# Two-layer transformer kernel: routing weights spread by DMA and applied on GpSimd, linear attention in another order

### What is the reference?

```python
# experts: scores -> 4 of 8 groups -> 8 experts; weights normalised into combine[token, expert]
def body(acc, expert):
    wg, wu, wd, w = expert
    h = silu(flat @ wg.T) * (flat @ wu.T)
    return acc + w[:, None] * (h @ wd.T), None
out, _ = scan(body, zeros_like(flat), (expert_gate, expert_up, expert_down, combine.T))
out = out + silu(flat @ shared_gate_w.T) * (flat @ shared_up_w.T) @ shared_down_w.T

# linear attention
q, k, v = split(x @ Wqkv + bqkv, 3)
q = q - q.mean(2); k = k - k.mean(2)
q2 = l2norm(q*q / (sum(q*q) + 1e-7), axis=-1)
k2 = l2norm(k*k / (sum(k*k) + 1e-7), axis=-2)
t2 = einsum('bnc,bcd->bnd', q2, einsum('bnc,bnd->bcd', k2, v)) / sqrt(N)
return (v + t2) @ Wln + bln
```

### What was edited?

In the experts the normalised weights are transposed in full float32, copied to SBUF, written to a DRAM tensor of 32 rows and read back by two transfers for each pair, each of which repeats one expert's row on 64 partitions. GpSimd multiplies by these rows; the matmul that spread them goes, as do the selection matrix and the split of the weights in two parts. The subtraction for the low part goes to VectorE for even pairs and the first twelve, and stays on GpSimd for the other 28. The first weighing is meant for six pairs behind the first projection (before: four), and the matmuls back down follow by four pairs (before: three). The shared expert's product goes straight to where its copy went. In linear attention the normalising of steps 2 and 3 goes from VectorE to ScalarE (scale and an offset that VectorE works out), statistics are taken one step earlier, reading of a step comes ahead of the next transpose, and the slots' second batch is normalised inside linear attention, ahead of the last output.

```diff
-    AHEAD = 4
-    SU, AW, HL = AHEAD + 1, 3, 4
+    AHEAD, LAG = 6, 4
+    SU, AW, HL, WB = AHEAD + 1, 3, 4, 4
...
-    sel = tmp("sel", [P, EP, P], F32R)
+    ct = tmp("ct", [E, 2, N2])
+    wbc = tmp("wbc", [P, WB, N2])
+    ct_rows = nc.dram_tensor("ct_rows", (STEPS, E, N2), F32, kind="Internal").ap()
...
-        return max(min(i - 3, weighed(i - 2)), -1)
+        return max(min(i - LAG, weighed(i - LAG + 1)), -1)
...
+    def on_vector(n):
+
+        return n % 2 == 0 or n < 2 * AHEAD
...
+    def low(eng, v, n):
+
+        eng.wait_ge(s["aw_hi"], n + 1)
+        need(eng, s["down"], n - HL + 1)
+        v.tensor_tensor(aw_lo[:, n % HL, :], aw[:, n % AW, :], aw_hi[:, n % HL, :].bitcast(F32),
+                        ALU.subtract).then_inc(s["lo_dve" if on_vector(n) else "lo_pool"], 1)
...
             linear.sync(sp)
+            for q in range(STEPS):
+                sp.wait_ge(s["ct"], q + 1)
+                sp.dma_start(ct_rows[q], ct[:, q % 2, :]).then_inc(s["rows"], 16)
+                sp.wait_ge(s["rows"], 16 * (q + 1))
+                for p in range(EP):
+                    m = EP * q + p
+                    need(sp, s["aw"], m - WB + 1)
+                    for e in range(2):
+                        sp.dma_start(wbc[e * I:(e + 1) * I, m % WB, :],
+                                     ct_rows[q, 2 * p + e:2 * p + e + 1, :].to_broadcast([I, N2])).then_inc(s[f"wb{m % WB}"], 16)
...
+            def weigh(n):
+
+                q, p = divmod(n, NP)
+                m = EP * q + p
+                low_done(pool, n - AW)
+                pool.wait_ge(s["su"], n + 1)
+                pool.wait_ge(s[f"wb{m % WB}"], 32 * (m // WB + 1))
+                nc.gpsimd.tensor_tensor(aw[:, n % AW, :], su[:, n % SU, :], wbc[:, m % WB, :], ALU.mult).then_inc(s["aw"], 1)
...
-            for n in range(PAIRS):
+            for n in range(PAIRS + 1):
                 q, p = divmod(n, NP)
-                if p == 0 and q + 1 < STEPS:
+                if p == 2 and q + 1 < STEPS:
                     norm_pool_rstd(nc, pool, s, "n", NT, T, N, q + 1)
                 if p == 11 and q == STEPS - 1:
                     norm_pool_rstd(nc, pool, s, "f", NT, T, N, 1)
-                low(n)
+                if n < PAIRS and p < EP:
+                    weigh(n)
+                if n > 0 and not on_vector(n - 1):
+                    low(pool, nc.gpsimd, n - 1)
...
-                for m in weigh_at(n):
-                    weigh(m)
                 q, p = divmod(n, NP)
                 if q + 1 < STEPS:
-                    route(q + 1, spot(q, p))
+                    route(q + 1, p)
+                for m in weigh_at(n - 2):
+                    if on_vector(m):
+                        low(dve, nc.vector, m)
...
-            def weights(n):
-
-                q, p = divmod(n, NP)
-                if p < EP:
-                    if p == 0:
-                        pe.wait_ge(s["ct"], q + 1)
-                    need(pe, s["aw"], n - 1 if p >= 2 else n - 2)
-                    nc.tensor.matmul(w_ps[p % 2][:, :], sel[:, p, :], ct2[:, q % 2, :], start=True, stop=True).then_inc(s["wb"], 1)
...
+    def vector_offsets(dve, q):
+        dve.wait_ge(s["n_rstd"], q)
+        nc.vector.scalar_tensor_tensor(nmr[:, :], N["mv"][:, 0:NT, 0], -1.0, N["rstd"][:, 0:NT], ALU.mult, ALU.mult).then_inc(s["nmr"], 1)
...
     def vector(dve):
+        vector_stats(dve, 2)
         vector_shifted(dve, 0)
+        vector_offsets(dve, 2)
         for q in range(1, STEPS):
-            if q + 1 < STEPS:
-                vector_stats(dve, q + 1)
             vector_kernel_norm(dve, q - 1)
-            if q == STEPS - 1:
+            if q >= 2:
+                vector_output(dve, q - 2)
+            vector_kernel(dve, q - 1)
+            if q + 2 <= STEPS:
+                dve.wait_ge(s["n_h0"], NT * (q + 1))
+            if q + 2 < STEPS:
+                vector_stats(dve, q + 2)
+            elif q + 2 == STEPS:
                 L.slots.vector_stats(dve)
-            vector_kernel(dve, q - 1)
-            if q + 1 < STEPS:
-                vector_apply(dve, q + 1)
             else:
                 dve.wait_ge(s["ht_ps"], STEPS)
                 L.slots.vector_apply(dve)
+                L.slots.vector_next_stats(dve)
             vector_scaled(dve, q)
+            if q + 2 < STEPS:
+                vector_offsets(dve, q + 2)
             vector_query_sums(dve, q - 1)
             vector_shifted(dve, q)
-            if q == STEPS - 1:
-                L.slots.vector_sums(dve, 0)
-            vector_output(dve, q - 1)
+        L.slots.vector_sums(dve, 0)
+        vector_kernel_norm(dve, STEPS - 1)
         L.slots.vector_norms(dve, 0)
-        vector_kernel_norm(dve, STEPS - 1)
         L.slots.vector_tokens(dve, 0)
         vector_kernel(dve, STEPS - 1)
         L.slots.vector_low(dve, 0)
+        vector_output(dve, STEPS - 2)
+        L.slots.vector_next_apply(dve)
+        L.slots.vector_token_maxima(dve, 0)
         vector_query_sums(dve, STEPS - 1)
-        L.slots.vector_token_maxima(dve, 0)
         L.slots.vector_slot_maxima(dve, 0)
         vector_output(dve, STEPS - 1)
...
+    def scalar_apply(act, q):
+        act.wait_ge(s["nmr"], q - 1)
+        act.wait_ge(s["ht_ps"], q)
+        for t, x in enumerate(tokens(q)):
+            nc.scalar.activation(h0[:, t, :], x, ACT.Identity, scale=N["rstd"][:, t:t + 1],
+                                 bias=nmr[:, t:t + 1]).then_inc(s["n_h0"], 1)
...
     def scalar(act):
         scalar_front(act, 1)
         for q in range(1, STEPS):
+            if q + 1 < STEPS:
+                scalar_apply(act, q + 1)
             scalar_keys(act, q)
-            if q == STEPS - 1:
+            if q + 1 < STEPS:
+                scalar_front(act, q + 1)
+            else:
                 L.slots.scalar_tokens(act, 0)
             scalar_queries(act, q)
...
             tensor_keys(pe, q)
+            tensor_read(pe, q - 1)
             if q + 1 < STEPS:
                 tensor_transposed(pe, q + 1)
             else:
                 L.slots.tensor_transposed(pe, 0)
-            tensor_read(pe, q - 1)
...
         L.slots.tensor_tokens(pe, 0)
-        tensor_read(pe, STEPS - 1)
         L.slots.tensor_token_logits(pe, 0, 0)
         L.slots.tensor_token_logits(pe, 0, 1)
+        tensor_read(pe, STEPS - 1)
         L.slots.tensor_slot_logits(pe, 0)
```

More of the change, by code:

```diff
@@ L153, in network @@
             T["sg"] = sb("sg", [P, 2, N2])
-            T["su"] = sb("su", [P, 5, N2])
+            T["su"] = sb("su", [P, 7, N2])
             T["aw"] = sb("aw", [P, 3, N2])
@@ L886, in experts @@
     u_ps = [banks["c"][:, i, :] for i in range(2)]
-    w_ps = [banks["a"][:, i, :] for i in range(2)]
     y_ps, o_ps = banks["y"], banks["o"]
+    out_ps = [banks["a"][:, 0, :]] * (STEPS - 1) + [banks["o"][:, :]]
     s = sems("e", [c + "_" + n for c in "nf" for n in NORM_SEMS] +
              ["ht_ps", "ht", "hi", "lo", "lg", "score", "fill", "gsum", "best", "seek", "left", "gmask", "masked", "top", "rest",
-              "w", "total", "tmax", "inv", "cw", "c_hi", "c_lo", "ct_ps", "ct", "sel", "below", "wb", "g", "u", "silu", "su", "aw",
-              "aw_hi", "aw_lo", "down", "yts", "o", "o_free"], own)
+              "w", "total", "inv", "cw", "ct_ps", "ct", "rows", "g", "u", "silu", "su", "aw",
+              "aw_hi", "lo_dve", "lo_pool", "down", "yts", "o", "o_free"] + [f"wb{k}" for k in range(WB)], own)
     linear.experts, linear.pairs, linear.steps = s, PAIRS, STEPS
@@ L907, in down_at, with routed, low_done @@
         return range(lowered(i - 1) + 1, lowered(i) + 1)
-    def spot(q, p):
-        return p - 2 if q == 0 and p < 16 else p
+    def routed(n):
+        q, p = divmod(n, NP)
+        return EP * q + min(p + 1, EP)
+    def on_vector(n):
+        return n % 2 == 0 or n < 2 * AHEAD
+    def low_done(eng, n):
+        if n < 0:
+            return
+        own_lows = [m for m in range(n + 1) if on_vector(m) == on_vector(n)]
+        eng.wait_ge(s["lo_dve" if on_vector(n) else "lo_pool"], len(own_lows))
+    def low(eng, v, n):
[3 more added lines that the diff above has]
+                        ALU.subtract).then_inc(s["lo_dve" if on_vector(n) else "lo_pool"], 1)
     TAIL = 6
@@ L984, in route @@
                     dve.wait_ge(s["top"], NT * (n + 1))
-                if p == 12:
+                if p == 11:
                     for t in range(NT):
@@ L990, in route @@
                                                    masked[:, :, :].rearrange("p t e -> p (t e)"), ALU.is_lt, ALU.mult).then_inc(s["w"], 1)
-                if p == 13:
+                if p == 12:
                     dve.wait_ge(s["w"], n + 1)
@@ L1009, in gated @@
                 dve.wait_ge(s["u"], n + 1)
-                need(dve, s["aw"], n - SU + 1)
-                nc.vector.tensor_tensor(su[:, n % SU, :], sg[:, n % 2, :], u_ps[n % 2][:, :], ALU.mult).then_inc(s["su"], 1)
-            def weigh(n):
-                q, p = divmod(n, NP)
```

(116 more changed lines are left out.)

26 lines of the change are left out of this document (7 added, 19 removed).

### Where does the old version spend its time?

One profiled execution on the slowest core, in us unless ns is written; L12 is line 12 of the kernel. 1 busy time (PEld: TensorE's weight loads), 2 busy tenths in 40 slices (PEclk: granted clock), 3 DMA queues, 4 the chain that ended last, 5 costly groups with the idle time before them and its releaser, 6 DMA issues. The chain is left out here.

```text
span 579.6 us, 8898 instructions
## 1 busy us (share of the span) xinstructions
PE 509.3 (88%) x3044; PEld 401.7 (69%) x3044; DVE 394.0 (68%) x1045; ACT 308.2 (53%) x510; POOL 167.8 (29%) x182
## 2 busy tenths in 40 slices
PE   4697999999986899789999999997858999999984
PEld 4365666766654678568778788686747888888873
DVE  6878788888794766886886866676555545556521
ACT  2685677777774356457556554532323445564440
POOL 5212222222212274364554556523110110101000
PEclk9999999999998799999999999996867999999998
DMA  3532122221300000000000000000000000000020
GB/s 101 155 105 80 49 78 74 85 84 52 126 1 20 0 2 0 1 0 2 1 1 1 1 1 2 0 1 1 1 0 1 1 1 0 0 2 1 1 64 9
DMA packets 14045, 15.98 MB, mean 28 GB/s; under 512 B 2442, under 2 KB 12212, under 8 KB 14004
## 3 DMA queue, kind: packets, MB, share of 16 engines
q1 hardware_dynamic: 13620, 15.14, 8.3%
q10 hardware_dynamic: 384, 0.33, 0.2%
HBM read 8.10 MB, written 1.06 MB: 16 GB/s over the span
## 5 line engine op out<-in xcount | busy, mean ns | idle before, releaser
L928 POOL TENSOR_TENSOR aw_lo<-aw,aw_hi 128x512 fp32r<-128x512 f32 x68 | 88.5, 1309 | 69.5 <-ACT aw_hi L1096 69.3
L497 DVE TENSOR_REDUCE a_mx<-a_ring 128x2 f32<-128x512 f32 x128 | 85.3, 684 | 24.1 <-PE a_ring L706 23.5
L588 ACT ACTIVATE a_pt<-a_st 128x512 f32<-128x512 f32 x128 | 74.1, 596 | 31.9 <-PE a_st L732 30.3
L1011 DVE TENSOR_TENSOR su<-sg,t_c 128x512 f32<-128x512 f32 x68 | 46.5, 684 | 35.3 <-PE t_c L1164 21.1
L706 PE MATMUL a_ring<-a_kblk,a_qs 96*128 96x512 f32 x128 | 63.8, 505 | 5.4 <-DMA a_kblk<-a_qk_lo 2.3
L1091 ACT ACTIVATE sg<-t_b 128x512 f32<-128x512 f32 x68 | 40.4, 594 | 51.6 <-PE t_b L1164 51.4
L732 PE MATMUL a_st<-a_qs,a_kblk 128*128 128x256 f32 x256 | 55.4, 301 | 4.7 <-ACT a_qs L580 2.4
L732 PEld LDWEIGHTS a_st<-a_qs,a_kblk 128*128 128x128 f32 x256 | 47.2, 196 | 17.0 <-ACT a_pt L588 7.6
L1096 ACT ACTIVATE aw_hi<-aw 128x512 fp32r<-128x512 f32 x68 | 42.4, 627 | 25.9 <-DVE aw L1020 25.2
L1020 DVE TENSOR_TENSOR aw<-su,t_a 128x512 f32<-128x512 f32 x64 | 44.0, 688 | 8.2 <-POOL aw_lo L928 1.5
L706 PEld LDWEIGHTS a_ring<-a_kblk,a_qs 96*128 96x128 f32 x128 | 25.9, 204 | 26.3 <-DVE a_mx L497 15.2
(11 more groups left out here) (296 smaller groups left out, 1171.4 us busy)
## 6 DMA issues: line engine op xcount, KB each, us to landing
a_qs<-a_qk_hi SPq DMA_DIRECT2D x16, 128.0 KB
a_kblk<-a_qk_hi SPq DMA_DIRECT2D x60, 32.0 KB
a_raw<-in_gu_dram SPq DMA_DIRECT2D x2, 576.0 KB, 3.7
a_qs<-a_qk_lo SPq DMA_DIRECT2D x8, 128.0 KB
a_wmod<-in_gu_dram SPq DMA_DIRECT2D x2, 512.0 KB, 3.5
a_kblk<-a_qk_lo SPq DMA_DIRECT2D x30, 32.0 KB
out_dram<-x SPq DMA_DIRECT2D x1, 896.0 KB, 4.6
x<-in_L_attn_q_dram SPq DMA_DIRECT2D x1, 768.0 KB, 4.4
```

The source lines that it names most:

```text
L497: nc.vector.tensor_reduce(mx[:, qt, g, 2 * ip:2 * ip + 2], ring[k % 2][:, :, :], AX.X, ALU.max).then_inc(s["max"], 1)
L588: nc.scalar.activation(pt[:, g % 2, nt, 2 * ip:2 * ip + 2, :], st[k % 2][:, :, :], ACT.Exp, scale=ATTN_SCALE).then_inc(s["pt"], 1)
L928: nc.gpsimd.tensor_tensor(aw_lo[:, n % HL, :], aw[:, n % AW, :], aw_hi[:, n % HL, :].bitcast(F32), ALU.subtract).then_inc(s["aw_lo"], 1)
L1011: nc.vector.tensor_tensor(su[:, n % SU, :], sg[:, n % 2, :], u_ps[n % 2][:, :], ALU.mult).then_inc(s["su"], 1)
```

### How fast was the old version?

| | |
|---|---|
| median of 3 runs | 581.76 us (581.09 to 583.95) |
| profiled execution | 581.36 us, span 579.6 us |
| TensorE busy | 509.3 us, 88% of the span |
| VectorE busy | 394.0 us, 68% |
| ScalarE busy | 308.2 us, 53% |
| GpSimd busy | 167.8 us, 29% |

### What happened to the run time?

Change in run time: +1.7%.

The changed kernel takes 592.26 us (median, 590.74 to 594.21) against 582.7 us beside it: ratio 1.0167, 95% interval 1.0119 to 1.0216: slower by 1.7%, clear of the noise. The profiled execution of the changed kernel has a span of 591.8 us.

What follows compares the result with a forecast made beforehand. The prediction took TensorE to bound the experts stage. Its terms, 14.7 - 2 - 2 + 2.5 + 2 = 15 us off 581.8 us, gave 566.5 us, range 558 to 577 us.

Steps and rivals of the forecast that it cites:

- The spreading matmul's slot of 0.23 us: Experts stage, TensorE: the matmul spreading the routing weights leaves 64 of 68 pairs, 64 x 0.23 = 14.7 us off.
- GpSimd fits by a narrow margin: Experts stage: GpSimd's weighings and subtractions take at most 1.97 us a pair against 2.1 us of matmuls; 2 us lost.
- Up to 7 us for two transfers one behind the other: Experts' start: first weights come up to 7 us late, mostly hidden by the six-pair lead and saved matmuls; 2 us lost.
- About 2.5 us for the second slot batch: Linear attention: second slot batch's statistics and normalising done ahead of the last output, about 2.5 us off the chain.
- perhaps 2 us for the rest of linear attention: Linear attention: the reordered normalising on ScalarE may give another 2 us.
- The rival: Experts stage: weighing and subtraction slow to 1.7 us or more, GpSimd bounds at 2.55 us a pair, 590 us; slower 0.07.

### Why was the prediction wrong?

The main cause of the slower time is the start of the experts' stage. From the start of pair 0 to that of pair 16 the changed kernel takes 66.1 us and the one before 45.3: 20.8 us lost, more than the 9.6 us by which the whole kernel became slower (592.26 against 582.7 us); later stretches gave back a part. The step of the prediction that failed first is the one that put the late first weights at 2 us, because a lead of six pairs would hide them. Two things make the loss. The first weights, sent to DRAM and back, arrive 6.6 us after they are ready to go, and the queues of GpSimd and ScalarE hold work of the next step's routing behind the instructions that wait for them. Then the six pairs in arrears are worked off in lockstep, because weighed products have a ring of only three buffers. With the weights made never late (the same transfers from another tensor, with no write ahead of them) the kernel took 577.49 us; with 1/std of the next step moved ahead of the first weighing, 583.67 us; with a ring of five buffers, 584.88 us. With weights never late and the ring of five together it took 570.85 us, and its first 16 pairs 44.0 us: the whole loss at the start was gone.

- **The spreading matmul's slot of 0.23 us goes in 64 pairs, so 14.7 us come off the stage.** The slot was right: a pair takes 2.33 us before and 2.09 us after wherever nothing is late. The step from the slot to the sum failed. From pair 16 to pair 67 the saving should be 48 x 0.24 = 11.5 us (2.33 less 2.09 is 0.24; three of these 51 pairs are the shared expert's and had no such matmul), and 2.9 us came (133.3 to 130.4). The stops at the steps' routing grew from 15.2 us (133.3 less 48 x 2.33 and 3 x 2.09) to 23.8 us (130.4 less 51 x 2.09) and ate the rest. Of this growth 3.7 us is TensorE's clock: 19 matmuls in that stretch came 0.43 us behind one another, none in the kernel before.
- **GpSimd fits by a narrow margin, with 2 us off for places where it does not.** GpSimd's work was about rightly sized: its 92 operations took 127.7 us, 121 were forecast, and from 370 to 380 us of the changed kernel, where it was busy 9.92 of 10 us, TensorE was busy for all ten. What was left out is what GpSimd's operations do to VectorE's. In pairs 16 to 67 the normalising of 128x128 tokens went from 0.56 to 0.97 us each. With weights never late and the ring of five, cutting GpSimd's weighing to half its width shortened that stretch by 12.5 us, from 131.1 to 118.6. So the loss behind this term is nearer to the 8.6 us by which the stops grew than to 2. Whether that gain came through VectorE or through products handed on earlier, no run parts.
- **Up to 7 us for two transfers one behind the other, of which the lead of six pairs hides most: 2 us left.** The transfers were rightly sized (6.6 us), the hiding was not: this is the step that cost most. A deeper lead hides a late operand only from the engine that runs ahead. The queues are in order: 1/std for the next step stood behind the weighings, TensorE's next transposes stood behind 1/std, and TensorE stood still for 13.3 us. Then six pairs had to be caught up through a ring of three: pairs 8 to 14 took 30.0 us, and 20.5 us with a ring of five. That a lead of four, with less to catch up, would have been cheaper is likely, but no run had one.
- **About 2.5 us for the second slot batch, and perhaps 2 us for the rest of linear attention.** Too small by more than half. With the experts as before, the new linear attention alone brought the kernel to 571.65 us, ratio 0.9834, some 10 us. The batch's normalising did leave the chain, but ScalarE's exponentials took its place, and that spot gave 1.6 us (5.9 to 4.3). Most of the gain lies between: the stretch from the last pair to the slots shrank from 67.1 to 54.4 us, and part of that is TensorE's clock (last section). In the changed kernel the same stretch takes 62.1 us, 7.7 more. Of these, 2.5 us are the experts' tail: their last matmul starts 9.9 us behind the last pair's first, and 7.4 us with the old experts. The other 5.2 us lie between there and the slots, where TensorE runs about the same 251 matmuls, at a mean granted clock of 0.81 in 52.2 us, and at 0.95 in 47.0 us with the old experts. Why the clock was lower there is open.
- **The rival: weighing and subtraction slow each other to 1.7 us or more, and GpSimd bounds the stage, 590 us.** That its time was nearly the one measured is luck, for its mechanism was not. GpSimd's two operations kept their medians at 1.29 us, and with the same 92 operations on it the kernel with weights never late and a ring of five took 570.85 us. Right in it was that the two engines get in each other's way; VectorE is the one that pays.

The sum that the runs support, by ratios: the new linear attention about -10 us; the experts' part about +20 us. In the profiled executions the experts' part is 16 us up to pair 67 (196.6 us against 181.0 in the kernel with the new linear attention alone) and the 8 us behind it, of which 5 go with the clock.

### What carries over to other kernels?

When an operand is moved to a slower way, list for each in-order queue what stands behind the first instruction that waits for it: work that does not need the operand has to go ahead, or the lead that was meant to hide the delay stops with it. When a lead is made deeper, the rings of its loop have to follow, or the backlog is worked off at the pace of the shortest one (three buffers here, for a backlog of six pairs). And before an idle engine is given work on SBUF, look at what its operations do to the other engine's small ones that carry the critical chain.

### What did the runs show of the hardware?

VectorE's operations are held up by GpSimd's. Some of its groups between pair 16 and pair 67 (busy us, mean ns), in the kernel before, from 240 to 372 us:

```profile
L74 DVE TENSOR_SCALAR h<-x,mv,rstd 128x128 f32<-128x128 f32 x12 | 6.0, 555 | 0.0
L56 DVE BATCH_NORM_STATS2 stats<-x 128x6 f32<-128x128 f32 x16 | 3.5, 278 | 0.0
L976 DVE TENSOR_TENSOR e_masked<-e_score,e_gmask 128x128 f32<-128x128 f32 x2 | 2.8, 1376 | 0.1
...
L995 DVE TENSOR_SCALAR e_tmax<-e_total 128x4 f32<-128x4 f32 x2 | 0.3, 169 | 0.1
```

and in the kernel after, from 255 to 385 us, with 103 us of GpSimd work in place of 70:

```profile
L1046 DVE TENSOR_TENSOR su<-sg,t_c 128x512 f32<-128x512 f32 x48 | 32.8, 685 | 38.0 <-ACT sg L1114 27.2 <-PE t_c L1189 10.5
...
L74 DVE TENSOR_SCALAR h<-x,mv,rstd 128x128 f32<-128x128 f32 x12 | 11.0, 971 | 0.3 <-POOL rstd L67 0.3
L56 DVE BATCH_NORM_STATS2 stats<-x 128x6 f32<-128x128 f32 x12 | 2.6, 278 | 0.0
L1028 DVE TENSOR_SCALAR e_tmax<-e_total 128x4 f32<-128x4 f32 x2 | 2.4, 1214 | 0.1
...
L1009 DVE TENSOR_TENSOR e_masked<-e_score,e_gmask 128x128 f32<-128x128 f32 x2 | 1.6, 794 | 0.1
```

An operation on four columns takes 1.2 us where 0.17 is its own, near the 1.29 us of one weighing, and 0.67 us beside weighings of 0.74 us: it looks like a wait for a whole GpSimd instruction, not like shared bandwidth. Which operation pays differs between the kernels: the mask product, two operations in either row, took 1.38 us before and 0.79 after. The gated product, with one input in PSUM, keeps its 0.685 us, and the statistics, with one input, their 0.278. The Trainium skill, "SBUF — State Buffer", section "Who interferes with whom", says that the pair of ports which the two engines share is held for a whole instruction, and that tensor_scalar operations and copies in a two-port mode, or operations with two SBUF inputs, compete for it, while one SBUF input outside those modes does not. These rows agree with it: 1.21 us for the four columns, 0.278 us unchanged for the statistics.

Each transfer that spreads one row over 64 partitions held SyncE's queue for 0.60 us at the median, two for each pair, and landed after 2.9 us.

TensorE's granted clock differed between the kernels. Windows of the kernel after (start:end us, length, busy us and counts of PE, PEld, DVE, ACT and POOL, the granted clock, then DMA); the second runs from the experts' last matmul to the slots:

```profile
205.00:255.00 50.00, 31.37 (x113) 23.95 (x114) 23.37 (x63) 19.17 (x32) 23.30 (x18) 0.76 0.27 86
...
395.30:447.50 52.20, 43.36 (x251) 37.93 (x250) 33.55 (x143) 20.13 (x37) 12.36 (x18) 0.81 0.00 1
```

of the kernel before, the first from the experts' last matmul to the slots:

```profile
374.80:434.50 59.70, 46.02 (x252) 40.02 (x251) 37.13 (x153) 17.48 (x30) 12.32 (x18) 0.78 0.00 1
...
430.00:440.00 10.00, 6.94 (x29) 6.05 (x29) 3.07 (x16) 1.36 (x3) 0.70 (x1) 0.50 0.00 0
```

and the same stretch of the experts as before with the new linear attention, and of the changed kernel with 1/std first:

```profile
378.50:425.50 47.00, 37.09 (x251) 32.15 (x250) 34.43 (x147) 20.65 (x38) 12.37 (x18) 0.95 0.00 1
...
385.60:433.60 48.00, 38.89 (x252) 33.69 (x251) 33.47 (x143) 20.17 (x37) 12.36 (x18) 0.91 0.00 1
```

The clock has two levels: a window at 0.50 ran at 1.2 GHz, one at 1.00 at 2.4 GHz, and one between them was partly at the lower level. During the 13.3 us stop the changed kernel's clock fell (1.00 from 202 to 204 us, 0.50 from 206 to 214), and a part of its first pairs ran at the lower level, with 0.43 us from matmul to matmul where 0.23 is usual. From the experts to the slots the same matmuls take the longer the lower the clock: with the new order 47.0 us at 0.95, 48.0 at 0.91 and 52.2 at 0.81. At a clock near this last one (0.78) the old order took 59.7 us. So of the 12.7 us by which the new linear attention alone shortened the way to the slots, some 7 (59.7 less 52.2) are by estimate its order's and some 5 (52.2 less 47.0) the clock's.
